# A cross-attention kernel on one core: PSUM banks shared out anew, and the products of TensorE in longer runs

**Profile.** How to read it: one execution, slowest core, us unless ns; L and a number is a source line. 1 busy time by engine, 2 the same in 40 slices (tenths; PEclk the granted TensorE clock), 3 DMA queues, 4 the chain that set the end, 5 groups by cost and what they waited for, 6 DMA issues and landing times.

```text
span 331.8 us, 5714 instructions
## 1 busy us (share of the span) xinstructions
PE 295.1 (89%) x1683; PEld 126.9 (38%) x1696; DVE 292.8 (88%) x506; ACT 221.9 (67%) x426; POOL 186.2 (56%) x262
## 2 busy tenths in 40 slices
PE   0638899999999999999999999999999999998435
PEld 0325434334334444344444444434444344333111
DVE  3657998899998999999999999999999999946884
ACT  4107877868677868786878877786868675874230
POOL 2844092675666574839393929293847552557340
PEclk9999999999999999999999999999999999999855
DMA  3776644365656576574747565757575554142202
GB/s 126 181 235 153 176 94 135 85 179 131 190 133 194 136 212 146 163 188 126 210 118 209 137 213 126 211 129 211 129 217 133 159 133 115 37 105 68 67 32 97
DMA packets 32030, 48.42 MB, mean 146 GB/s; under 512 B 9088, under 2 KB 9344, under 8 KB 32000
## 3 DMA queue, kind: packets, MB, share of 16 engines
q1 hardware_dynamic: 31568, 47.01, 53.9%
q0 software_dynamic: 432, 1.05, 1.1%
HBM read 13.63 MB, written 4.19 MB: 54 GB/s over the span
## 4 chain that ended last, share of the span: by engine, by line
PE 79%; DVE 9%; issue 3%; DMA 3%; SPq 2%; ACT 2%; POOL 1%; POOLq 0%
PE ps_st L836 20%; PE ps_o L861 18%; PE ps_s L849 17%; PE ps_den L867 13%; PE ps_y L946 4%; DVE neg_max L653 4%; PE ps_small L914 3%; SPq L300 2%; DMA stack<-max_rows 2%; PE ps_small L905 2%; PE ps_small L929 2%; DVE pair_sums L665 1%; ACT q_t L560 1%; DMA x_in<-in_x 1%; DVE stats L681 1%
## 5 line engine op out<-in xcount | busy, mean ns | idle before, releaser
L653 DVE TENSOR_REDUCE neg_max<-ps_s 128x1 f32<-128x512 f32 x248 | 162.9, 699 | 17.8 <-PE ps_s L849 16.5
L570 ACT ACTIVATE probs<-ps_st 128x512 f32<-128x512 f32 x256 | 139.2, 593 | 34.0 <-PE ps_st L836 32.1
L849 PE MATMUL ps_s<-stack 96*128 96x512 f32 x248 | 104.6, 425 | 19.0 <-DMA stack<-halves 16.5
L836 PE MATMUL ps_st<-stack 97*128 97x512 f32 x256 | 114.5, 452 | 0.9 <-DMA stack<-max_rows 0.9
L861 PE MATMUL ps_o<-probs,v_t 128*32 128x512 f32 x512 | 68.0, 604 | 0.9 <-ACT o_sb L500 0.8
L836 PEld LDWEIGHTS ps_st<-stack 97*128 97x128 f32 x256 | 48.8, 193 | 50.0 <-issue 26.5
L849 PEld LDWEIGHTS ps_s<-stack 96*128 96x128 f32 x248 | 48.5, 197 | 37.0 <-issue 14.7
L665 DVE TENSOR_TENSOR pair_sums<-probs 128x512 f32<-128x512 f32 x64 | 62.3, 973 | 0.0
L456 POOL TENSOR_TENSOR z<-z,magic 128x512 f32<-128x512 f32 x13 | 16.7, 1281 | 67.4 <-DVE magic L758 67.4
L406 POOL TENSOR_TENSOR rstd<-moments,eps 128x1 f32<-128x1 f32 x32 | 11.8, 368 | 47.3 <-DVE moments L688 35.5
L867 PE MATMUL ps_den<-probs,ones 128*32 128x512 f32 x256 | 33.9, 604 | 0.0
(11 more groups left out here) (83 smaller groups left out, 287.9 us busy)
## 6 DMA issues: line engine op xcount, KB each, us to landing
stack<-halves SPq DMA_DIRECT2D x192, 128.0 KB, 2.8
x_in<-in_x SPq DMA_DIRECT2D x16, 256.0 KB, 2.9
c_in<-in_ctx SPq DMA_DIRECT2D x16, 256.0 KB, 2.9
x_res<-in_x SPq DMA_DIRECT2D x16, 256.0 KB, 3.7
out_x<-y_sb SPq DMA_DIRECT2D x16, 256.0 KB, 3.8
inv_sb<-inv_rows SPq DMA_DIRECT2D x15, 256.0 KB, 3.5
w_f<-in_L_ffn_input POOLq DMA_DIRECT2D x1, 1024.0 KB, 7.0
stack<-max_rows SPq DMA_DIRECT2D x32, 4.0 KB
```

The lines of the kernel that those rows point to most:

```text
L570: nc.scalar.activation(probs[:, t % 2, PAIR * (s % 2) + u // CHUNKS, u % CHUNKS, :], ps_st[u % 2][:], ACT.Exp, scale=SM_SCALE).then_inc(pr ...
L653: nc.vector.tensor_reduce(neg_max[:, n % 2, u:u + 1], s_bank(s, u)[:], AX, ALU.max, negate=True).then_inc(maxed, 1)
L836: nc.tensor.matmul(ps_st[u % 2][:], k_stack[0:ONES_ROW + 1, slot, c * P:(c + 1) * P], q_stack[0:ONES_ROW + 1, slot, :], start=True, stop=T ...
L849: nc.tensor.matmul(s_bank(s, u)[:], q_stack[0:ONES_ROW, slot, c * P:(c + 1) * P], k_stack[0:ONES_ROW, slot, :], start=True, stop=True).the ...
```

**Timings so far.**

| what | value |
|---|---|
| time, median of three | 333.73 us |
| profiled execution: its own time, its span | 333.57 us, 331.8 us |
| TensorE matmul busy | 295.1 us (89%) |
| VectorE busy | 292.8 us (88%) |
| ScalarE busy | 221.9 us (67%) |
| GpSimd busy | 186.2 us (56%) |
| chain that ended last | PE 79%, DVE 9%, issue 3%, DMA 3% |
| maxima (L653) | x248, mean 699 ns |
| pair sums (L665) | x64, mean 973 ns |

**Reference program.**

```python
def xattn(q, k, v, gamma):               # (8, 256, 512) each; 8 heads of 32 channels
    qk = einsum('bhdq,bhdl->bhql', qh, kh) / sqrt(32)
    return gamma * einsum('bhql,bhdl->bhdq', softmax(qk), vh)

def ffn(input1, input2, scale, scale1):  # input2 is 512 x 512
    q1 = (input1 * scale).astype(float8_e4m3fn)
    q2 = (input2 * scale1).astype(float8_e4m3fn)
    return einsum('bmk,kn->bmn', q1 / scale, q2 / scale1)

x = x + tanh(g_xattn) * xattn(layernorm(x), ctx, ctx, gamma)
x = x + tanh(g_ffn) * ffn(layernorm(x), w, scale, scale1)
```

**Modification.** The eight PSUM banks become three for `ps_st`, three for `ps_s`, one `ps_acc` that holds o, then the sums, then y in turn, and one for transposes. TensorE makes the eight score products of a head in one run; after the first head of an even step come two groups of attention products, after the second the other two; after the first head of an odd step come the three groups of sums, after the second the feed-forward product. The copies of o and the sums, the loads of the context (a ring of five), the split of k and the order on ScalarE and VectorE move with it.

```diff
+S_RING, ST_RING = 3, 3
-FIRST_STEP, LAST_STEP = -6, STEPS + 10
+FIRST_STEP, LAST_STEP = -8, STEPS + 10
-C_RING = 4
+C_RING = 5
...
+        ps_acc = pb("ps_acc")
         ps_small = pb("ps_small")
...
-                def load():
+                def load_c():
+                    t = (s + 8) // 2
...
+                def load_x():
                     t = (s + 6) // 2
...
-                load()
+                load_x()
+                load_c()
...
                 def save_attention():
-                    t = (s - 4) // 2
-                    if even and runs(t, TILES):
+                    t = (s - 3) // 2
+                    if not even and runs(t, TILES):
...
                 def split_k():
-                    t = (s + 5) // 2
-                    if not even and runs(t, TILES):
+                    t = (s + 6) // 2
+                    if even and runs(t, TILES):
...
                 exponentials(1)
-                save_max_rows()
                 normalise_x()
                 normalise_x1()
                 exponentials(2)
                 exponentials(3)
+                save_max_rows()
                 split_q()
-                save_q8()
+                save_sums()
                 exponentials(4)
                 exponentials(5)
                 save_v()
-                save_sums()
+                save_q8()
...
+                if even:
+                    add_product()
+                    maximum(0)
+                    maximum(1)
+                    sum_pair(0)
+                    round_weights(s, 0)
+                    maximum(2)
+                    maximum(3)
+                    measure_x1()
+                    round_weights(s, 1)
+                    maximum(4)
+                    maximum(5)
+                    moments_of_x1()
+                    sum_pair(1)
+                    maximum(6)
+                    maximum(7)
+                    if s == STEPS + 2:
+                        finish_last()
+                else:
+                    maximum(0)
+                    maximum(1)
+                    invert_sums()
                     sum_pair(0)
...
+                    maximum(2)
+                    maximum(3)
+                    powers_of_two()
+                    round_weights(s, 1)
+                    measure_x()
+                    maximum(4)
+                    maximum(5)
+                    magic_numbers()
+                    moments_of_x()
+                    sum_pair(1)
+                    maximum(6)
+                    maximum(7)
+                    gain_of_rows()
...
-                        upto(pe, probs_ready, UNITS * s + u - 1)
+                        upto(pe, probs_ready, UNITS * s + u + 1 - ST_RING)
...
+                        upto(pe, maxed, block + 1 - S_RING)
...
+                def attend(first, last):
                     t = (s - 2) // 2
+                    if not (even and runs(t, TILES)):
                         return
+                    if first == 0:
+                        upto(pe, v_t_saved, t + 1)
+                        upto(pe, den_saved, t)
+                        upto(pe, y_added, t - 3)
+                    for c in range(first, last):
+                        upto(pe, probs_ready, 2 * UNITS * (t + 1) - CHUNKS + c + 1)
                         for h in range(HEADS_PER_TILE):
                             rows = slice(D * h, D * h + D)
+                            done = nc.tensor.matmul(ps_acc[rows, :], v_t[:, t % 2, c, rows], probs[:, t % 2, h, c, :],
+                                                    start=c == 0, stop=c == CHUNKS - 1)
+                    if last == CHUNKS:
+                        done.then_inc(pv_done, 1)
+
+                def add_up():
+                    t = (s - 3) // 2
+                    if even or not runs(t, TILES):
+                        return
+                    upto(pe, o_saved, t + 1)
...
+                    sums_of(probs[:, t % 2, :, 2, :], True, False)
+                    sums_of(probs[:, t % 2, :, 3, :], False, False)
+                    upto(pe, pairs_summed, HEADS_PER_TILE * (t + 1))
+                    sums_of(pair_sums[:, t % 2, :, :], False, True).then_inc(sums_done, 1)
...
                 def product():
...
+                        upto(pe, den_saved, min((s - 3) // 2 + 1, TILES))
...
-                for u in range(UNITS):
-                    scores_t(u)
-                    scores(u)
-                    if u % 2 == 1:
-                        attend(u // 2)
-                    if u == 1:
-                        transpose_max()
-                    if u == 3:
-                        transpose_v()
-                        transpose_q8()
-                    if u == 5:
+                for j in range(PAIR):
+                    for u in range(CHUNKS * j, CHUNKS * (j + 1)):
+                        scores_t(u)
+                        scores(u)
+                        if u == CHUNKS + 1:
+                            transpose_v()
+                            transpose_q8()
+                    if j == 0:
                         transpose_max()
+                        attend(0, 2)
+                        add_up()
+                    else:
+                        attend(2, CHUNKS)
                         product()
```

More of the change, by code:

```diff
@@ L176, in build @@
         ones = sb("ones", [P, D])
[L178 to L181, removed]
+        ps_st = [pb(f"ps_st{n}") for n in range(ST_RING)]
+        ps_s = [pb(f"ps_s{n}") for n in range(S_RING)]
+        ps_acc = pb("ps_acc")
         ps_small = pb("ps_small")
-        ps_y = pb("ps_y")
         def x1_of(t):
             return x_res[:, t % 2, :] if in_place(t) else x1[:, t % 2, :]
-        def s_bank(s, u):
-            return (*ps_s, ps_o, ps_den)[u % 4] if s < 0 else ps_s[u % 2]
         def stacks_copied(eng, t):
@@ L333, in broadcast_sums @@
                             [P // SUM_STEP, SUM_STEP, L])).then_inc(inv_broadcast, DMA)
-                def load():
+                def load_c():
+                    t = (s + 8) // 2
+                    if even and runs(t, TILES):
+                        upto(sp, k_hi_ready, t - C_RING + 1)
+                        upto(sp, k_lo_ready, t - C_RING + 1)
+                        upto(sp, v_t_ready, t - C_RING + 1)
+                        sp.dma_start(c_in[:, t % C_RING, :], c_t[t, :, :]).then_inc(c_loaded[t % C_RING], DMA)
+                def load_x():
                     t = (s + 6) // 2
@@ L340, in load @@
                         sp.dma_start(x_in[:, t % 2, :], x_t[t, :, :]).then_inc(x_loaded[t % 2], DMA)
[L341 to L344, removed]
                 def load_residual():
@@ L419, in step @@
                 even = s % 2 == 0
-                if s == FIRST_STEP + 2:
+                if s == FIRST_STEP + 4:
                     constants()
@@ L495, in save_attention @@
                 def save_attention():
-                    t = (s - 4) // 2
-                    if even and runs(t, TILES):
+                    t = (s - 3) // 2
+                    if not even and runs(t, TILES):
                         upto(act, pv_done, t + 1)
                         upto(act, x1_ready, t - 1)
-                        nc.scalar.copy(o_sb[:, t % 2, :], ps_o[:]).then_inc(o_saved, 1)
+                        nc.scalar.copy(o_sb[:, t % 2, :], ps_acc[:]).then_inc(o_saved, 1)
                 def save_sums():
@@ L507, in save_sums @@
                         upto(act, den_spread, DMA * t)
-                        nc.scalar.copy(den_sb[:], ps_den[:]).then_inc(den_saved, 1)
+                        nc.scalar.copy(den_sb[:], ps_acc[:]).then_inc(den_saved, 1)
                 def save_max_rows():
@@ L567, in exponentials @@
                         if u == 0:
-                            upto(act, pv_done, t - 1)
+                            upto(act, sums_done, t - 1)
                         nc.scalar.activation(probs[:, t % 2, PAIR * (s % 2) + u // CHUNKS, u % CHUNKS, :],
-                                             ps_st[u % 2][:], ACT.Exp, scale=SM_SCALE).then_inc(probs_ready, 1)
+                                             ps_st[(UNITS * s + u) % ST_RING][:], ACT.Exp, scale=SM_SCALE).then_inc(probs_ready, 1)
                 save_attention()
@@ L648, in maximum @@
                     if runs(n, STEPS):
-                        upto(dve, s_ready, UNITS * n + u + 1)
+                        block = UNITS * n + u
+                        upto(dve, s_ready, block + 1)
                         if u == 0:
                             upto(dve, max_t_ready, n - 1)
-                        nc.vector.tensor_reduce(neg_max[:, n % 2, u:u + 1], s_bank(s, u)[:], AX, ALU.max,
+                        nc.vector.tensor_reduce(neg_max[:, n % 2, u:u + 1], ps_s[block % S_RING][:], AX, ALU.max,
                                                 negate=True).then_inc(maxed, 1)
@@ L661, in sum_pair @@
                         upto(dve, probs_ready, UNITS * n + CHUNKS * j + 2)
```

(67 more changed lines are left out.)

**Estimate beforehand.** TensorE and VectorE were both taken as full, so VectorE bounds the gain. The sum was 333.7 - 2.5 (steady tiles) + 1.5 (ends) = 332.7 us, between 326 and 343.

**Effect.** Run time went up by 8.7%.

| kernel | median us | ratio to before, 95% interval |
|---|---|---|
| before | 334.03 (332.73 to 335.15) | 1 |
| after | 364.43 (360.23 to 365.76) | 1.087 (1.0765 to 1.0975) |

Each kernel ran four times; the ratio leaves out the changed kernel's run of 365.76 us, which fell in a slower state. The change makes the kernel 30 us slower; 332.7 us was forecast. The profiled execution took 363.92 us, its span is 362.1 us (before 333.57 and 331.8). TensorE's busy time is about the same (296.7 us against 295.1), VectorE's is lower (283.0 against 292.8): the time went into waits.

A forecast was written before the change was run, and what follows sets the result against it.

The forecast's parts named there:

- the first one: Steady tiles: TensorE busy 17.35, VectorE 17.05 of 17.43 us, so at most 0.38 us of TensorE's gain shows per tile.
- the way to the other side: Steady tiles: VectorE stalls some 0.3 us for x1, one more pair sum collides; 0.86 us lost per tile, 347 us.
- No reason that fewer: VectorE's four pair sums per tile: as many still collide with GpSimd, taking 1.24 us each instead of 0.68 alone.
- TensorE 0.4 to 0.8 us less per tile in longer runs: Score products on TensorE: eight breaks per tile for attention groups become four, saving 0.4 to 0.8 us of its time.
- Half of VectorE's slack would become time: Some 14 steady tiles: of at most 5.3 us that could show, half is expected, -2.5 us.
- the lumps: Odd steps: three sum groups in one half step, only the product in the next, which three banks do not quite bridge.
- The two ends: Start and end: +1.5 us, as the last tile's sums wait for o's copy and the context load precedes x.

**Why the prediction was wrong.**

- The main cause, which the prediction did not see: ScalarE's split of k was moved to the end of the even step, where it waits for a DMA that the same step issues late, because the copy of the max rows, whose DMA is ahead of it in the queue, was moved behind the normalisation of x. ScalarE takes its work in order, so the copy of o and the next exponentials stood behind that wait, TensorE and VectorE behind those, and the delay came round through GpSimd to the normalisation of the next tile. This loop was 19.7 us long at its shortest; a tile had taken 17.43. With the split alone put back the kernel took 349.1 us, with the normalisations alone moved behind the max rows 349.2, against 364.4 with the change and 334.0 before: either gave back 15 of the 30 us. In the kernel before, the early split alone, with its earlier load, cost 0.6 us (334.4 against 333.8 beside it); with the late max rows as well it took 343.4 us, but there TensorE's only wait, 0.55 us per tile, was for the copy of the max rows, so whether the same loop closes with the old banks is open.
- The step that failed was the first one: two engines are full, so a tile can change only by what VectorE gives up or loses, the ends apart. No run speaks against the bound that it put on the gain. But the sum had no term for the moves in ScalarE's order; ScalarE was busy 67% of the span, and the split of k and the max rows were put at nothing without a reason. The place of the split alone was worth 15.3 us (364.4 to 349.1). Both engines were full before (17.35 and 17.05 of 17.43 us); after the change neither was (17.49 and 16.21 of 19.73 us), and the limit was an order of work that passed through four engines and a DMA queue.
- Named as the way to the other side: VectorE, asked for x1's statistics earlier, would stall 0.3 us per tile. The mechanism was right and the size off: 1.75 us per tile. In part that came from a gain: the two pair sums that stand between the magic numbers, with which GpSimd rounds to float8, and x1's statistics took 0.66 and 0.68 us where they had taken 1.24 and 1.39, so VectorE was there 1.3 us sooner still, and x1 came 7.5 us after the magic numbers where it had come 7.1 us after them. On top of the loop the stall cost nothing (putting it right alone gave 367.0 us), but with the split put back as well it was worth another 9.3 us (349.1 to 339.8).
- "No reason that fewer" pair sums collide with GpSimd's work: the long ones became fewer (before, the pair sum of 1.24 us at 182.75 ran beside an operation of GpSimd from 182.16 to 183.45). Their mean fell from 973 to 777 ns, and to 741 with the split of k and x1's statistics both put back, where VectorE was 1.1 us per tile less busy than before (15.96 against 17.05). The time did not fall with it.
- TensorE 0.4 to 0.8 us less per tile in longer runs: 17.35 us fell to 17.00 with both put back, so 0.35, just under the estimate.
- Half of VectorE's slack would become time, as three banks do not quite bridge the lumps: with both put back the kernel took 339.8 us, ratio 1.019 (1.0156 to 1.0224), and a tile 17.84 us, 0.41 longer than before, though both engines had less to do. TensorE waited once per tile, 0.84 us, for VectorE to free a score bank, so the lumps cost more than the shorter work gave, and the banks and runs, with what other order was left as changed, gained nothing. Whether more score banks or another order on VectorE would take that wait away was not tried.
- The two ends, put at +1.5 us: from the first copy of o to the thirteenth, twelve tiles, the change lost 25.4 us (234.97 against 209.57) of the 30.3 by which its span grew, so start and end lost 4.9. In the last tile TensorE waits 1.04 us for y and 0.69 us for the copy of o to leave the shared bank; the second of these was foreseen, the size was not.

**What to carry to other kernels.**

In a kernel that is pipelined over tiles, each in-order engine joins its jobs into a chain, and the chains of several engines can close into a loop whose length, not any engine's work, is the period. When an instruction moves on an engine with spare time, look at what it waits for in its new place, how late that comes, and what stands behind it; follow that through the other engines until it comes back, and add up the legs. A wait is worth something only on the longest loop: here 22 us of waiting for x1's statistics were worth nothing before the first loop was cut and 9.3 us after.

**What the runs showed of the hardware.**

One tile of the changed kernel took 21.49 us where the quickest took 19.73, with a mean granted clock of 0.92; in the other tiles from 89 to 290 us it is 1.00. In that tile the granted clock was 0.50 from 193.5 to 196.0 us, the lower of the two levels (1.2 and 2.4 GHz), and the three groups of sums took 4.48 us from start to end, where they take 2.78 in the tile from 231.76 us: 1.7 us more. Before the clock fell TensorE had been idle for 1.61 us and then busy for 1.9. Its timeline in that tile:

```profile
191.64 0.50 PE L850 MATMUL ps_st<-stack 97*128 97x512 f32 x1 [1.61 <-ACT probs L573]
...
192.42 2.81 PE L894 MATMUL ps_acc<-probs,ones 128*32 128x512 f32 x16
...
194.98 1.92 PE L894 MATMUL ps_acc<-pair_sums,ones 128*32 128x512 f32 x8
```

So a tile can pay for a wait and then for a slower clock behind it. The length of the wait alone does not tell when: waits of 1.32 to 1.49 us at the same place in three tiles before it left the clock at 1.00. With x1's statistics alone put back, tiles with waits of 1.60, 1.67 and 2.01 us there had a mean clock of 0.92 and took 21.3 to 21.7 us, but tiles with 1.65, 1.72 and 2.15 us had 1.00. What brings the fall is not shown, and no run here took the clock apart from the waits.
